# Interleaving sums and quantising passes on VectorE in an attention and ternary-FFN kernel

### What does this kernel compute?

```python
xn = layernorm(x)
x = x + attention(xn) + ffn(xn)

def ternary_quant(w, g=64):              # per group of 64 weights
    scale = clip(mean(abs(w_g)), 1e-8)
    q = clip(round(w_g / scale), -1, 1)
    return q * scale                     # its value; in bf16

def ffn(x):                              # D = 2048, hidden = 8192
    gate, up = split(x @ ternary_quant(w_gate_up).T)
    h = silu(gate) * up
    return rms_norm(h) @ ternary_quant(w_proj).T
```

### Which lines change?

In the gate-and-up stage, VectorE alternates the five sum steps of pair j+2 with the six passes of pair j+1; there are four A buffers instead of two, and ScalarE makes A early in the step. The two 512-column tiles of silu and of square share one buffer each half. The small matmul moves from chunk eight to chunk two. In the projection, sums and passes alternate likewise, each with its own A buffers; weights of blocks 3 to 15 are loaded in quarters, each as soon as TensorE has used that quarter of the old block; TensorE takes the chunks outermost and the token halves inside, except in the last block, which is evicted and stored by halves. `acc` and `ost` have one buffer instead of two. One small scale operation (a cast) per block is folded away.

```diff
@@ absolute (ScalarE) @@
-                if u >= 2:
+                if 2 <= u < 8 * NPQ or u >= 8 * NPQ + 2 * NPAIR:
                     e.wait_ge(S["af"], u - 1)
+                elif u >= 8 * NPQ + 4:
+                    e.wait_ge(S["af"], u - 3)
@@ gate-and-up, ScalarE @@
             for j in range(NPAIR + 1):
                 if j >= 1:
                     silu(j - 1, 1)
-                    square(j - 1, 1)
                 if NPO <= j + 2 < NPAIR:
                     absolute(unit_of_pair(j + 2, 0))
-                if j < NPAIR:
-                    silu(j, 0)
+                if j >= 1:
+                    square(j - 1, 1)
                 if NPO <= j + 2 < NPAIR:
                     absolute(unit_of_pair(j + 2, 1))
                 if j < NPAIR:
+                    silu(j, 0)
                     square(j, 0)
@@ projection, ScalarE @@
-            for t in range(NPQ, 16):
-                for x in range(8):
-                    absolute(unit_of_db(t, x))
+            for db in range(15):
+                for x in range(4):
+                    if NPQ <= db + 1 < 16:
+                        absolute(unit_of_db(db + 1, x))
+                    if NPQ <= db + 2 < 16:
+                        absolute_sum(db + 2, x)
@@ weight loads of the projection (GpSimd queue) @@
             for t in range(NPQ, 16):
-                e.wait_ge(S["p_mm"], t - 2)
-                e.dma_start(out=WP[t % 3][:, :], in_=wp_d[t, :, :]
-                            ).then_inc(wp_ld[t % 3], 16)
+                for x in range(4):
+                    e.wait_ge(S["p_mm"], 4 * (t - 3) + x + 1)
+                    e.dma_start(out=WP[t % 3][:, 2048 * x:2048 * x + 2048],
+                                in_=wp_d[t, :, 2048 * x:2048 * x + 2048]
+                                ).then_inc(wx_ld[4 * (t % 3) + x], 16)
@@ gate-and-up, VectorE @@
             for j in range(NPAIR + 1):
                 if j >= 1:
                     gate(j - 1, 1)
-                if NPO <= j + 1 < NPAIR:
-                    scale_pair(j + 1)
-                    quantise(unit_of_pair(j + 1, 0))
-                    quantise(unit_of_pair(j + 1, 1))
-                if j < NPAIR:
-                    gate(j, 0)
-                if NPO <= j + 2 < NPAIR:
-                    reduce_pair(j + 2)
+                q, u = NPO <= j + 1 < NPAIR, unit_of_pair(j + 1, 0)
+                s = NPO <= j + 2 < NPAIR
+                if q:
+                    scale_pair(j + 1)
+                    over(u)
+                if s:
+                    sum_pair(j + 2, 0)
+                if q:
+                    over(u + 1)
+                if s:
+                    sum_pair(j + 2, 1)
+                if q:
+                    scaled(u)
+                if s:
+                    sum_pair(j + 2, 2)
+                if q:
+                    scaled(u + 1)
+                if j < NPAIR:
+                    gate(j, 0)
+                if q:
+                    signed(u)
+                if s:
+                    sum_pair(j + 2, 3)
+                if q:
+                    signed(u + 1)
+                if s:
+                    sum_pair(j + 2, 4)
@@ projection, VectorE @@
-            for db in range(17):
-                if db >= 1:
-                    evict_p(db - 1)
-                if NPQ <= db + 1 < 16:
-                    for x in range(4, 8):
-                        quantise(unit_of_db(db + 1, x))
-                if NPQ <= db + 2 < 16:
-                    reduce_db(db + 2)
-                    e.wait_ge(S["scl"], NPAIR + db + 3)
+            for db in range(1, 16):
+                q, s = NPQ <= db + 1 < 16, NPQ <= db + 2 < 16
+                if q:
+                    e.wait_ge(S["scl"], NPAIR + db + 2)
+                for x in range(4):
+                    u = unit_of_db(db + 1, x)
+                    if q:
+                        over(u)
+                    if s:
+                        sum_db(db + 2, (0, 3, 4, 7)[x])
+                    if q:
+                        scaled(u)
+                    if x == 1:
+                        weigh_p(db - 1, 0, TQ, 4 * db)
+                    elif s:
+                        sum_db(db + 2, (1, 0, 5, 8)[x])
+                    if q:
+                        signed(u)
+                    if x == 1:
+                        add_p(db - 1, 0, TQ, db)
+                    elif s:
+                        sum_db(db + 2, (2, 0, 6, 9)[x])
+                if s:
+                    sum_db(db + 2, 10)
+            for hf in range(2):
+                weigh_p(15, hf * 512, 512, 61 + hf)
+                add_p(15, hf * 512, 512, 16 + hf)
@@ TensorE @@
-                        if (hf, gu, k) == (0, 0, 8) and NPO <= j + 1 < NPAIR:
+                        if (hf, gu, k) == (0, 0, 2) and NPO <= j + 1 < NPAIR:
                             scale_sum(j + 1)
...
+                if db == 15:
+                    for hf in range(2):
+                        for c in range(64):
+                            ii = part(c, hf)
+                        ii.then_inc(S["p_mm"], 1)
+                    continue
+                for x in range(4):
+                    for c in range(16 * x, 16 * x + 16):
+                        for hf in range(2):
+                            ii = part(c, hf)
+                    ii.then_inc(S["p_mm"], 1)
```

More of the change, by code:

```diff
@@ L193, in build_nc @@
     W = [at("W_%d" % i, 4096, BF16, o=R0 + 8 * i * KB) for i in range(4)]
[L194 to L197, removed]
+    A = [at("A_%d" % i, 2048, BF16, o=o)
+         for i, o in enumerate((R0 + 32 * KB, R0 + 36 * KB, H0 + 124 * KB,
+                                R0 + 42 * KB))]
+    As = [at("As_%d" % i, 2048, BF16, o=R0 + o * KB)
+          for i, o in enumerate((4, 28))]
+    ss_ = [at("ss_%d" % i, 512, BF16, o=R0 + (40 + i) * KB) for i in range(2)]
+    E0 = R0 + 44 * KB
+    mask = at("mask_sb", 256, BF16, o=E0)
+    idb = at("idb_sb", 128, BF16, o=E0 + 512)
+    st6 = [at("st6_%d" % i, 24, F32, o=E0 + 768 + 96 * i) for i in range(2)]
+    mv = [at("mv_%d" % i, 2, F32, o=E0 + 960 + 32 * i) for i in range(2)]
+    lnc = [at("lnc_%d" % i, 4, F32, o=E0 + 1024 + 32 * i) for i in range(2)]
     WP = [at("WP_0", 8192, BF16, o=R0 + 8 * KB),
@@ L200, in build_nc @@
           at("WP_2", 8192, BF16, o=X0 + 16 * KB)]
-    acc = [at("acc_%d" % i, TQ, F32, o=R0 + 4 * i * KB) for i in range(2)]
-    ost = [at("ost_%d" % i, TQ, F32, o=R0 + (24 + 4 * i) * KB)
-           for i in range(2)]
+    acc = at("acc", TQ, F32, o=R0)
+    ost = at("ost", TQ, F32, o=R0 + 24 * KB)
     inv = at("inv", TQ, F32, o=R0 + 40 * KB)
-    assert R0 + 44 * KB <= SB
+    assert R0 + 46 * KB <= SB
     PS = nc.alloc_psum_tensor("PS", [128, 4096], F32)
@@ L261, in build_nc @@
              + ["wp_ld%d" % i for i in range(3)]
-             + ["ac_ld%d" % i for i in range(2)]
-             + ["out_st%d" % i for i in range(2)])
+             + ["wx_ld%d" % i for i in range(12)]
+             + ["ac_ld", "out_st", "sb", "sf"])
     with contextlib.ExitStack() as stack:
@@ L276, in build_nc @@
                                      group("ac_st", 2), group("wp_ld", 3))
-        ac_ld, out_st, pq_st = (group("ac_ld", 2), group("out_st", 2),
-                                group("pq_st", 2))
+        ac_ld, out_st, pq_st = S["ac_ld"], S["out_st"], group("pq_st", 2)
+        wx_ld = group("wx_ld", 12)
         block = stack.enter_context(nc.Block())
@@ L333, in _ @@
             e.wait_ge(S["gu_mm"], 2 * NPAIR)
[L334 to L337, removed]
+            e.dma_start(out=acc[:, :], in_=accd[0, :, :]).then_inc(ac_ld, 16)
+            for db in range(15):
                 e.wait_ge(S["p_out"], db + 1)
[L339 to L345, removed]
+                e.dma_start(out=out_d[db, :, :], in_=ost[:, :]
+                            ).then_inc(out_st, 16)
+                e.dma_start(out=acc[:, :], in_=accd[db + 1, :, :]
+                            ).then_inc(ac_ld, 16)
+            for hf in range(2):
+                e.wait_ge(S["p_out"], 16 + hf)
+                e.dma_start(out=out_d[15, :, hf * 512:hf * 512 + 512],
+                            in_=ost[:, hf * 512:hf * 512 + 512]
+                            ).then_inc(out_st, 16)
+            e.wait_ge(out_st, 16 * 17)
         @block.gpsimd
@@ L615, in _, with absolute_sum @@
                          ).then_inc(S["inv_a"], 1)
-            for t in range(NPQ, 16):
-                for x in range(8):
-                    absolute(unit_of_db(t, x))
+            def absolute_sum(t, x):
+                m = 4 * (t - NPQ) + x
+                unit_loaded(e, unit_of_db(t, x))
+                if m >= 2:
+                    e.wait_ge(S["sf"], m - 1)
+                e.activation(As[x % 2][:, :],
+                             WP[t % 3][:, 2048 * x:2048 * x + 2048], AF.Abs,
+                             scale=2.0).then_inc(S["sb"], 1)
+            for db in range(15):
+                for x in range(4):
[3 more added lines that the diff above has]
```

(140 more changed lines are left out.)

85 lines of the change are left out of this document (36 added, 49 removed).

### What does the profiler show before the change?

One profiled execution on the slowest core, in us unless ns is written; L12 is line 12 of the kernel. 1 busy time (PEld: TensorE's weight loads), 2 busy tenths in 40 slices (PEclk: granted clock), 3 DMA queues, 4 the chain that ended last, 5 costly groups with the idle time before them and its releaser, 6 DMA issues.

```text
span 2392.8 us, 31434 instructions; the slowest of 8 cores (2373.9 to 2392.8 us)
## 1 busy us (share of the span) xinstructions
PE 2233.6 (93%) x10432; PEld 1020.0 (43%) x10432; DVE 1758.9 (74%) x2356; ACT 1057.5 (44%) x1205; POOL 74.0 (3%) x143
## 2 busy tenths in 40 slices
PE   5898999899998699999999999999999999999998
PEld 2443444444443244444444444444444444444443
DVE  5557675665656436888888888888888538888884
ACT  4699554454545212333333443333334315544441
POOL 0000000000000000000000000000000000000000
PEclk9999999999999799999999999999999999999999
DMA  7874354646446893333433333334333145544430
GB/s 215 192 135 115 74 98 85 107 87 105 94 99 106 139 226 124 71 71 71 71 71 68 65 66 68 71 71 71 71 67 68 57 136 123 115 106 101 100 81 36
DMA packets 186876, 232.95 MB, mean 97 GB/s; under 512 B 158048, under 2 KB 158304, under 8 KB 173664
## 3 DMA queue, kind: packets, MB, share of 16 engines
q0 software_dynamic: 20016, 136.32, 32.0%
q1 hardware_dynamic: 164112, 76.80, 12.7%
q10 hardware_dynamic: 2592, 17.83, 2.3%
HBM read 300.12 MB, written 23.07 MB: 135 GB/s over the span
## 4 chain that ended last, share of the span: by engine, by line
DVE 41%; PE 36%; issue 11%; ACT 7%; DMA 4%; DVEq 1%; SPq 0%; ACTq 0%; POOLq 0%
PE PS L921 12%; DVE A L671 9%; DVE A L669 9%; PE PS L1022 7%; ACT A L473 6%; PE PS L987 5%; DVE W L674 3%; DVE Tr L725 3%; DVE Tr L722 3%; PE PS L1094 2%; PE PS L978 2%; DMA xf<-x_kv 2%; DVE Tr L692 2%; DVE Tr L695 2%; PE PS L953 2%
## 5 line engine op out<-in xcount | busy, mean ns | idle before, releaser
L1063 PE MATMUL PS<-XT,W 128*128 128x512 bf16 x4096 | 914.9, 379 | 0.0
L1063 PEld LDWEIGHTS PS<-XT,W 128*128 128x128 bf16 x4096 | 400.9, 98 | 477.4
L1094 PE MATMUL PS<-Hb,WP 128*128 128x512 bf16 x2048 | 448.4, 382 | 26.8 <-DVE WP L674 26.8
L473 ACT ACTIVATE A<-W 128x2048 bf16<-128x2048 bf16 x128 | 244.5, 1911 | 421.1 <-DVE W L674 406.1
L1094 PEld LDWEIGHTS PS<-Hb,WP 128*128 128x128 bf16 x2048 | 200.5, 98 | 274.3 <-issue 37.9
L473 ACT ACTIVATE A<-WP 128x2048 bf16<-128x2048 bf16 x104 | 197.2, 1908 | 240.1 <-DVE WP L674 163.9
L551 ACT ACTIVATE P<-PS,Mn 128x1024 bf16<-128x1024 f32 (+1 forms) x192 | 172.9, 900 | 200.9 <-DVE Mn L800 185.0
L921 PE MATMUL PS<-XT,Wk 128*128 128x512 bf16 x1024 | 234.0, 383 | 9.8 <-ACT QO L510 9.8
L800 DVE TENSOR_REDUCE Mn<-PS 128x1 f32<-128x1024 f32 (+1 forms) x192 | 183.8, 958 | 80.2 <-PE PS L953 66.9
L671 DVE TENSOR_TENSOR A<-A,sc 128x2048 bf16<-128x2048 bf16 x180 | 220.6, 1225 | 19.1 <-DVE A L669 0.5
L669 DVE TENSOR_TENSOR A<-A,sc 128x2048 bf16<-128x2048 bf16 x180 | 219.7, 1221 | 11.8 <-DVE sc L738 11.8
(11 more groups left out here) (92 smaller groups left out, 1838.5 us busy)
## 6 DMA issues: line engine op xcount, KB each, us to landing
W<-wgu POOLq DMA_DIRECT2D x64, 1024.0 KB, 8.1
WP<-wp POOLq DMA_DIRECT2D x13, 2048.0 KB, 15.1
xf<-x_kv ACTq DMA_DIRECT2D x16, 1024.0 KB, 6.6
Wv_sb<-Wv POOLq DMA_DIRECT2D x16, 512.0 KB, 14.4
Wk<-Wk POOLq DMA_DIRECT2D x16, 512.0 KB, 6.5
accd<-ast SPq DMA_DIRECT2D x16, 512.0 KB, 3.7
acc<-accd SPq DMA_DIRECT2D x16, 512.0 KB, 4.2
out<-ost SPq DMA_DIRECT2D x16, 512.0 KB, 2.8
```

The costliest lines, as they stand in the source:

```text
L473: e.activation(a[:, :], w[:, c:c + 2048], AF.Abs, scale=2.0).then_inc(S["ab"], 1)
L1063: ii = e.matmul(bank(gb(hf) + gu), w[:, k * 256 + gu * 128:k * 256 + gu * 128 + 128], XT4[:, 0, k, hf * 512:hf * 512 + 512], start=(k == 0 ...
L1094: ii = e.matmul(bank(pb(db) + hf), WP[db % 3][:, c * 128:(c + 1) * 128], Hb[:, c * TQ + hf * 512:c * TQ + hf * 512 + 512], start=(c == 0), ...
```

### What were the times without the change?

| | |
|---|---|
| time, median of 3 (lowest to highest) | 2394.89 us (2391.94 to 2733.14) |
| time of the profiled execution | 2394.39 us |
| its span, slowest core (all cores) | 2392.8 us (2373.9 to 2392.8) |
| TensorE matmul busy | 2233.6 us, 93% |
| VectorE busy | 1758.9 us, 74% |
| ScalarE busy | 1057.5 us, 44% |
| granted TensorE clock, mean of the slowest core | 0.982 |
| chain that ended last | VectorE 41%, TensorE 36%, issue 11%, ScalarE 7%, DMA 4% |

### What was expected?

The prediction took TensorE to set the pace once VectorE's sums and weights came in time. Its terms, 29 + 33 + 1 = 63 us, took 2395 us to 2332; it stated 2334 us, range 2321 to 2362.

### Did it help?

Run time went down by 2.4%.

The kernel took 2337.53 us (median of 4, 2334.02 to 2339.80) against 2396.64 us before: ratio 0.9763, 95% interval 0.9747 to 0.9779. It is faster by 2.4%. Some executions show a lower granted clock on several cores and run longer (one of the four before took 2733.14 us), and every ratio is taken without them.

The account below looks back on a forecast made before the run.

Parts of the forecast that it names:

- The main cause: Gate-and-up and projection: TensorE waits for VectorE, 29.4 us for group sums and 26.8 us for quantised weights.
- Independent neighbours on VectorE: Gate-and-up: independent operations start 1.15 us apart, dependent ones 1.33; about eight dependent neighbours vanish per period, some 1.4 us.
- The spare time at the small matmul: Gate-and-up: the last sum ends about 14.4 us into a step, leaving TensorE about 1 us to spare.
- Gate-and-up, 29 us predicted: Gate-and-up: the period falls from 15.36 to 14.88 us, saving 29 us over 61 steps.
- Projection, 33 us predicted: Projection: TensorE's pace makes the stage 440 us, with 2 us more for its start; 33 us less.
- 0.215 us a matmul: Projection: TensorE needs 0.215 us per matmul when not waiting (465 in 100 us), 27.5 us per 128.
- about 26 us a block: Projection: VectorE needs about 26 us per block, 22 operations of 1.15 us and four short ones.
- The step that failed: Stages ahead of gate-and-up, including the query projection: the forecast's sum has no term for them.
- The end, 1 us predicted: After the last matmul: the tail handles half a tile, 1 us less.

### Why was the prediction right, and where it was off?

The prediction said 2334 us (2321 to 2362) and the kernel took 2337.5, ratio 0.9763 (0.9747 to 0.9779). The total was right, but partly by luck: three of its terms were off, one by 15 us one way and two by 5 and 13 us the other way, and these errors cancelled. (The forecast also stands 2 us above its own sum, 2332, with no reason given.)

**The main cause was named.** The kernel is faster because VectorE no longer makes TensorE late. Before, TensorE waited for VectorE in two stages, 29.4 us for the group sums in gate-and-up and 26.8 us for quantised weights in the projection (slowest core). After, both waits are gone and TensorE is 86% of the chain that ended last. Gate-and-up fell from 981.8 to 937.8 us (44.0), the projection from 471.8 to 443.5 us (28.3), the end from 6.1 to 4.5 us (1.6). The early stages gave back 12.9 us (921.1 to 934.0). That makes 61.0 us; the median span of the cores fell by 60.4.

**Independent neighbours on VectorE, 0.18 us each: right.** The prediction said that two VectorE operations in a row start 0.18 us closer together when the second does not need the first. A dependent pair starts 1.33 us apart, an independent one 1.13 to 1.15. Operations of one kind show it too: two scale passes of different units take 2.35 us together, two sums of which the second needs the first take 2.55 us, all of 1.22 us each. With passes and sums put back in separate runs in gate-and-up alone, the stage took 961.8 us, 24.0 more, and VectorE produced its sum every 15.02 us (before that run the estimate was 14.9) instead of keeping to TensorE's 14.68. The spare time at the small matmul was predicted as about 1 us and measured as 1.27. The Trainium skill's page "VectorE: DVE Perf Modes", section "The DRAIN you can't avoid", says that the next operation does not start until the pipe is empty, that in its measurement of eight copies a semaphore after each cost nothing extra, and that a next operation that is not held starts earlier. By the first two alone, reordering would save nothing. This case's trace does not agree with that: an operation that needs the one just before it starts 1.33 us after it, and one that does not starts 1.13 us after it, and the measurement decides. It agrees with the third: an independent operation starts 1.13 us after one that takes 1.22.

**Gate-and-up, 29 us predicted, 44.0 measured: the term was too small.** It counted only the idle time that the profile lists before the small f32 matmul, the one that joins the group sums (0.48 us a step). That idle time begins where the matmul before it ends, 0.16 us after the next one starts in full flow (a matmul shows 0.38 us and they start 0.22 us apart). By the starts, the small matmul began 0.83 us after the matmul before it, against 0.22 in the kernel after, so it was 0.61 us late; and the next matmul followed it by 0.51 us, against 0.43. That is 0.69 us a step, against periods of 15.36 and 14.68 us. Over the 62 small matmuls of the stage it is 39.4 us of late starts and 4.6 us of slower passage on the slowest core, together the 44.0 us. The Trainium skill's page "TensorE: Matmul & The Clock Gate", section "Step-by-step: what each phase is for", says that weight loads are pulled ahead under running matmuls; the trace agrees, since with the sums early the weight load of the small matmul shows no idle time before it, and with the sums late it shows 0.92 us, or 0.57 us where they are only just late.

**Parts of the gate-and-up gain.** The order of VectorE's work is worth 24.0 us: that is what the stage lost with the order alone put back. Four buffers with early |2w| (ScalarE's tile that VectorE sums) and the early small matmul make up the other 20.0. In the rows of single steps this is the wait of VectorE's second sum for |2w|: the second sum started 1.66 us after the first before and 1.32 us after it in the kernel with the order alone put back, as much as the period of a step fell (15.36 to 15.02 us). The early place of the small matmul is worth 0.4 us beside the alternating order: with it alone put back the stage took 938.2 us. What it is worth in the old order was not run.

**Projection, 33 us predicted, 28.3 measured: somewhat too large.** The forecast of the stage after, 442 us, was near the 443.5 measured. Of the 5 us missing, 3.4 lie in the time before: 475.2 us was read on the slowest core, and the median of the eight was 471.8. The other 1.5 lie in the stage after: 0.215 us a matmul came from a count of records in a window and made 440 us of the stage, full flow is 0.216 (441.8 us on the quickest cores), and the median core took 1.7 us more. VectorE needed what was foretold, about 26 us a block (27.48 from block to block on the slowest core, of which 1.81 were a wait for ScalarE), though 22 long operations were counted and there are 21. The reason was also less simple than foretold. With the order of passes and sums put back, the stage took 453.5 us: the order is worth 10.0 us. With whole-block loads on top of that it took 456.2 us: loading by quarters was worth 2.8 us in that plain order. The remaining 15.5 us belong to the rest: separate buffers for the |2w| of the sums and one operation fewer cut VectorE's time per block from 30.55 to 29.20 us in the same order of work, some 16 us over 12 blocks. That last share rests on the trace and the remainder, not on a run of its own; the new order of TensorE's matmuls had no run of its own either.

**The step that failed: nothing was charged to the early stages.** The diff also quantises the ready-made blocks (the first three weight blocks of the projection, quantised ahead of time) two units at a time, during the query projection, with two buffers for their |2w|. The prediction passed over it. ScalarE then waits 2.4 us for each pair's first sign pass, which frees a buffer, with the query evictions behind it; TensorE waits 20.5 us instead of 9.8 on core 0, and the stretch from first query to first key matmul grows from 120.5 to 133.2 us. With the units taken one by one it is 120.4 us again and the kernel takes 2319.0 us, ratio 0.9697 (0.9674 to 0.9719). With the pairs kept and four buffers it is 120.2 us on the six cores that kept their clock. So this part costs about 13 us, and the gain of the rest was above the forecast by about as much (74 us against 63).

**The end, 1 us predicted, 1.6 measured.** With the last block evicted and stored by halves, 4.5 us are left after the last matmul.

### What carries over to other kernels?

When an engine runs near the pace of the one it feeds, put independent operations between dependent ones, and give each interleaved stream its own buffers: two units side by side over two buffers stop the engine that fills them, and everything queued behind it there. Price a wait on TensorE by the starts of the matmuls around it, in a step with the wait and in one without, not by the listed idle time alone (0.69 against 0.45 us here). Read every hunk of a diff against the stage in which it runs; the one nobody speaks of cost a fifth of the gain here.

### What did the runs show of the hardware that was not expected?

- From the end of the last sum to the start of the small f32 matmul that reads it, 0.25 us passed where the sum came late, before and in the kernel with passes and sums in separate runs (median of 62 steps each). From the start of the small matmul (128x256, two records) to the next one, 0.51 us passed there, and 0.43 us when the sum was 1.27 us early. So a sum that ends just when its matmul is due still costs: in the step shown for passes and sums apart it ended at 1424.99, the matmul was due at 1424.97 and started at 1425.25.
- After its wait for queries TensorE started at the lower clock level, 1.2 GHz (granted clock 0.50). The first 12 matmuls after the 15.84 us wait took 5.28 us, 0.43 from start to start, twice the 0.216 of full flow; the kernel before shows the same after its 9.78 us wait. Inside the stretch from first query to first key matmul only the kernel after has such a place, eight matmuls behind its 4.53 us wait (granted clock 0.52), which cost 1.7 us in all. Of the 12.7 us lost in that stretch, 10.7 are more waiting (20.5 against 9.8), and most of the rest is this.
- TensorE's steady pace did not move with the added load of alternating VectorE and ScalarE work: 33 matmuls took 7.12 us before (1409.78 to 1416.90) and after (1402.68 to 1409.80).
